# Two chained transformer layers on one core: inputs and mask laid out turned by the host, fills and loads in another order, constant matmuls in the last chain

**Profiler page.** One profiled execution on the slowest core, in us unless ns is written; L12 is line 12 of the kernel. 1 busy time (PEld: TensorE's weight loads), 2 busy tenths in 40 slices (PEclk: granted clock), 3 DMA queues, 4 the chain that ended last, 5 costly groups with the idle time before them and its releaser, 6 DMA issues.

```text
span 565.9 us, 10727 instructions
## 1 busy us (share of the span) xinstructions
PE 508.9 (90%) x3888; PEld 339.5 (60%) x3888; DVE 407.4 (72%) x1093; ACT 313.1 (55%) x633; POOL 126.4 (22%) x195
## 2 busy tenths in 40 slices
PE   3476999999999999999999999999999988999854
PEld 1343757767766776675766567565666655665433
DVE  6158557798677888578788887788697879786431
ACT  1121575565556465655666656675566676576711
POOL 8541022131033021211230310222020232112110
PEclk9998799999999999999999999999999999999986
DMA  4977055323025236145244233334234234500000
GB/s 127 131 155 138 3 70 83 44 33 44 2 31 75 31 49 83 22 42 63 49 44 49 48 40 46 45 38 59 31 40 58 40 45 47 57 11 12 12 9 10
DMA packets 48612, 28.51 MB, mean 50 GB/s; under 512 B 2200, under 2 KB 48176, under 8 KB 48560
## 3 DMA queue, kind: packets, MB, share of 16 engines
q1 hardware_dynamic: 48560, 27.82, 34.8%
HBM read 7.22 MB, written 1.05 MB: 15 GB/s over the span
## 4 chain that ended last, share of the span: by engine, by line
PE 63%; DMA 18%; DVE 6%; ACT 4%; SPq 3%; POOL 3%; issue 2%; POOLq 0%; ACTq 0%; DVEq 0%
DMA stacks<-qk_part 13%; PE bank L679 9%; PE bank L740 9%; PE bank L723 9%; PE bank L791 6%; PE bank L805 5%; PE bank L715 4%; DMA stacks<-max_rows 4%; PE bank L671 4%; PE bank L627 3%; SPq L533 3%; PE bank L754 3%; PE bank L675 2%; ACT p_sb L910 2%; DVE neg_max L976 2%
## 5 line engine op out<-in xcount | busy, mean ns | idle before, releaser
L976 DVE TENSOR_REDUCE neg_max<-bank 128x2 f32<-128x512 f32 (+1 forms) x352 | 232.3, 683 | 52.8 <-PE bank L679 51.9
L910 ACT ACTIVATE p_sb<-bank 128x512 f32<-128x512 f32 x352 | 204.1, 597 | 77.5 <-PE bank L723 72.6
L679 PE MATMUL bank<-stacks 96*128 96x256 bf16 (+1 forms) x768 | 137.5, 268 | 2.1 <-DMA stacks<-qk_part 2.1
L723 PE MATMUL bank<-stacks 128*128 128x256 bf16 (+1 forms) x768 | 133.9, 265 | 5.8 <-ACT p_sb L910 4.0
L679 PEld LDWEIGHTS bank<-stacks 96*128 96x128 bf16 x768 | 73.0, 100 | 39.3 <-issue 7.5
L723 PEld LDWEIGHTS bank<-stacks 128*128 128x128 bf16 x768 | 69.2, 98 | 41.3 <-ACT p_sb L910 10.4
L740 PE MATMUL bank<-p_sb,v_sb 128*32 128x512 f32 (+1 forms) x768 | 85.5, 562 | 2.8 <-ACT p_sb L910 2.3
L917 ACT ACTIVATE ot_sb<-bank 128x512 f32<-128x512 f32 x48 | 28.7, 597 | 71.0 <-PE bank L740 71.0
L671 PE MATMUL bank<-sm_q,ident_b 128*128 128x512 bf16 x128 | 48.6, 380 | 1.3 <-DMA stacks<-qk_part 1.3
L715 PE MATMUL bank<-sm_k,ident_b 128*128 128x512 bf16 x128 | 48.7, 380 | 0.5 <-ACT p_sb L910 0.3
L740 PEld LDWEIGHTS bank<-p_sb,v_sb 128*32 128x32 f32 x768 | 21.3, 109 | 40.1 <-issue 39.1
(11 more groups left out here) (96 smaller groups left out, 636.6 us busy)
## 6 DMA issues: line engine op xcount, KB each, us to landing
stacks<-qk_part SPq DMA_DIRECT2D x144, 128.0 KB
sm_int<-self_mask SPq DMA_DIRECT2D x8, 256.0 KB, 6.5
w_sb<-w SPq DMA_DIRECT2D x3, 512.0 KB, 7.8
x_in<-x SPq DMA_DIRECT2D x8, 128.0 KB, 4.3
ctx_in<-ctx SPq DMA_DIRECT2D x8, 128.0 KB, 4.5
out<-result SPq DMA_DIRECT2D x8, 128.0 KB, 1.8
row<-bias_row SPq DMA_DIRECT2D x1, 960.0 KB, 14.1
stacks<-max_rows SPq DMA_DIRECT2D x48, 12.0 KB
```

What stands on the lines that cost most here:

```text
L679: mm = nc.tensor.matmul(dst[:, e * keys:(e + 1) * keys], q_stack[n % 3][0:ROWS_S, h0 + e, qt * P:(qt + 1) * P], k_stack[n % 3][0:ROWS_S, h ...
L723: mm = nc.tensor.matmul(dst[:, e * qs:(e + 1) * qs], k_stack[n % 3][0:ROWS_T, h0 + e, kt * P:(kt + 1) * P], q_stack[n % 3][0:ROWS_T, h0 + ...
L910: nc.scalar.activation(p_sb[:, kt, h0:h0 + heads_in, q0:TOKENS], t_bank(n, u)[:, :].rearrange("p (h q) -> p h q", h=heads_in), ACT.Exp, sc ...
L976: nc.vector.tensor_reduce(neg_max[n % 2][:, qt, h0:h0 + heads_in], s_bank(n, u)[:, :].rearrange("p (h k) -> p h k", h=heads_in), axis=AX.X ...
```

**Old kernel.**

| | before |
|---|---|
| median of 3 runs | 565.66 us (564.23 to 567.48) |
| profiled execution, its own time | 567.62 us |
| span in the profile | 565.9 us |
| PE (TensorE matmul) busy | 508.9 us (90%) |
| DVE (VectorE) busy | 407.4 us (72%) |
| ACT (ScalarE) busy | 313.1 us (55%) |
| POOL (GpSimd) busy | 126.4 us (22%) |
| 0 to 35 us: PE busy | 15.05 us |
| 35 to 70 us: PE busy | 28.83 us |
| 70 to 505 us: PE busy | 421.14 us |
| 505 to 545 us: PE busy | 34.69 us |
| 545 to 566 us: PE busy | 9.22 us |

**Computes.**

```python
def mha(q_in, kv_in, mask):            # 16 heads of 8
    q, k, v = q_in @ Wq + bq, kv_in @ Wk + bk, kv_in @ Wv + bv
    scores = q @ k.T / sqrt(8)         # 256 x 256 for each head
    attn = softmax(where(mask, scores, -BIG))
    return (attn @ v) @ Wo + bo

# layer 0: queries x, keys and values of the context, keys j < i only, row 0 of attn set to 0
x = layer_norm(x + mha(x, ctx, causal))
x = layer_norm(x + relu(x @ W1 + b1) @ W2 + b2)
# layer 1
x = layer_norm(x + mha(x, x, self_mask))       # self_mask: 256 x 256 of each batch
x = layer_norm(x + mha(x, ctx, key_mask))
x = layer_norm(x + relu(x @ W1 + b1) @ W2 + b2)
```

**Patch.**

- The host also passes x and the context turned (features x tokens) and the self mask turned. A causal task's x and context are loaded turned into `xc_t` and no longer turned by TensorE and copied by ScalarE; the turned self mask is loaded and made into a bias by GpSimd, where TensorE had turned the bias and ScalarE copied it.
- x has a buffer for each batch, which also takes the result; two result buffers and their waits are gone.
- Stack 0 is zeroed by VectorE, stacks 1 and 2 by ScalarE. The rows of ones and v_sb are set by GpSimd for stack 0 and by VectorE for stacks 1 and 2. A part's copy into a stack waits for the zeros alone.
- The first weights are loaded in two halves, between x and the context; the large loads come one task later.
- In the last task 13 constant matmuls (128 x 512, bf16, results unused) follow the product with Wo, 2 follow the turning of x, and 3 follow the second up product, which has a bank of its own.
- AT is another table for all 24 tasks, with 1,024 steps for 1,040. In the first task v now comes before q and k.

```diff
...
 AT = [
-    {"in": 0, "a_in": 0, "part2": 0, "qk": 1, "a_qk": 1, "d_qk": 1, "part3": 1, "v": 2, "d_v": 3, "plus": 4,
-     "stack0": 4, "stack1": 5, "stack2": 6, "r": (7, 8, 9, 11, 12, 13, 14, 16, 17, 18, 19, 20), "a_turn0": 9,
-     "s": (10, 12, 13, 14, 15, 16, 18, 19, 20, 21, 23, 24), "a_turn1": 10, "rstd": 13, "tplus": 14, "e": (15,
...
+    {"v": 0, "a_qk": 0, "d_v": 0, "part2": 0, "qk": 1, "part3": 1, "stack0": 1, "d_qk": 2, "stack1": 2,
+     "a_turn0": 3, "stack2": 3, "s": (4, 5, 6, 7, 8, 9, 10, 11, 12, 13, 15, 16), "a_turn1": 4, "plus": 4, "r":
+     (6, 7, 8, 9, 10, 11, 12, 14, 15, 16, 17, 18), "e": (7, 8, 9, 10, 11, 13, 15, 17, 18, 19, 20, 21), "max0":
+     9, "load": 9, "max1": 10, "store": 10, "rstd": 12, "split0": 13, "turn0": 14, "tplus": 15, "a_pv0": 16,
...
+        def up_bank(n, half):
+            return O_BANK if n == N - 1 and half == 1 else TAIL_BANK
...
-            return after_causal[b] if l == CAUSAL else result[b % 2]
+            return after_causal[b] if l == CAUSAL else x_in[b]
...
-        SET = (5, 5, 4)
+        SET = (4, 4, 3)
 
         def constant_rows(eng, k):
 
-            for i, (what, is_) in enumerate(((stacks[k][:, :, :, :].bitcast(f32), 0.0),
-                                             (k_stack[k][96:ROWS_T].bitcast(f32), ONE_ONE),
+            eng.wait_ge(zeroed[k], 1)
+            for i, (what, is_) in enumerate(((k_stack[k][96:ROWS_T].bitcast(f32), ONE_ONE),
                                              (q_stack[k][0:1].bitcast(f32), ONE_ONE), (v_sb[k][:], 1.0),
                                              (max_part[k % 2][:, :, :, 24:TURN], 0.0))[0:SET[k]]):
                 if i:
                     eng.wait_ge(buffers_set[k], i)
                 eng.memset(what, is_).then_inc(buffers_set[k], 1)
...
-                if b >= 3:
-                    sp.wait_ge(*in_pe.upto(AT_TASK[CAUSAL, b - 3]))
-                if b >= 4:
-                    sp.wait_ge(*plus_pool.upto(AT_TASK[CAUSAL, b - 4]))
-                sp.dma_start(x_in[b % 4][:], tokens(x, b)).then_inc(x_loaded[b % 4], 16)
-                sp.dma_start(ctx_in[b % 3][:], tokens(ctx, b)).then_inc(ctx_loaded[b % 3], 16)
+                sp.dma_start(xc_t[b][:, 0, :], x_t[b, :, :]).then_inc(t_loaded[b], 16)
+                sp.dma_start(xc_t[b][:, 1, :], ctx_t[b, :, :]).then_inc(t_loaded[b], 16)
+                sp.dma_start(x_in[b][:], tokens(x, b)).then_inc(x_loaded[b], 16)
...
             def load_mask(n):
 
                 b = BATCH[n]
                 if b > 0:
                     sp.wait_ge(*mask_dve.upto(AT_TASK[SELF, b - 1]))
-                sp.dma_start(sm_int[:], self_mask[b:b + 1, :, :].rearrange("a (t p) k -> (a p) t k", p=P))\
-                    .then_inc(sm_loaded, 16)
+                    sp.wait_ge(*mask_pool.upto(AT_TASK[SELF, b - 1]))
+                sp.dma_start(sm_int[:], tokens(self_mask, b)).then_inc(sm_loaded, 16)
+                sp.dma_start(smt_int[:], tokens(self_mask_t, b)).then_inc(smt_loaded, 16)
...
-                        sp.wait_ge(buffers_set[k], SET[k])
+                        sp.wait_ge(zeroed[k], 1)
...
             def load_rest(n):
 
-                if n == 0:
+                if n == 1:
                     sp.dma_start(row[:, 3:NROW, :], row_view[:, 3:NROW, :]).then_inc(row_loaded, 16)
                     sp.dma_start(km_int[:], key_mask).then_inc(km_loaded, 16)
-                if n == 1:
+                if n == 2:
                     sp.dma_start(w1_sb[:], w1.rearrange("n i f -> i n f")).then_inc(w1_loaded, 16)
                     sp.dma_start(w2_sb[:], w2.rearrange("n (c f) o -> f n c o", f=P)).then_inc(w2_loaded, 16)
-                if n == 2:
+                if n == 3:
                     sp.dma_start(w4_sb[:, 4:4 * LAYERS, :], w4_view[:, 4:4 * LAYERS, :]).then_inc(w4_loaded, 16)
 
             row_view = bias_row.rearrange("(a n) d -> a n d", a=1).broadcast_to([P, NROW, D])
             w4_view = w4.rearrange("n i o -> i n o")
+            sp.dma_start(xc_t[0][:, 0, :], x_t[0, :, :]).then_inc(t_loaded[0], 16)
+            sp.dma_start(w4_sb[:, 0:2, :], w4_view[:, 0:2, :]).then_inc(weights0, 16)
+            sp.dma_start(xc_t[0][:, 1, :], ctx_t[0, :, :]).then_inc(t_loaded[0], 16)
+            sp.dma_start(col[:], bias_col).then_inc(col_loaded, 16)
+            sp.dma_start(w4_sb[:, 2:4, :], w4_view[:, 2:4, :]).then_inc(weights1, 16)
+            sp.dma_start(row[:, 0:3, :], row_view[:, 0:3, :]).then_inc(row_loaded, 16)
             sp.dma_start(x_in[0][:], tokens(x, 0)).then_inc(x_loaded[0], 16)
-            sp.dma_start(ctx_in[0][:], tokens(ctx, 0)).then_inc(ctx_loaded[0], 16)
-            sp.dma_start(w4_sb[:, 0:4, :], w4_view[:, 0:4, :]).then_inc(weights0, 16)
-            sp.dma_start(col[:], bias_col).then_inc(col_loaded, 16)
-            sp.dma_start(row[:, 0:3, :], row_view[:, 0:3, :]).then_inc(row_loaded, 16)
...
-                if l == CAUSAL:
-                    pe.wait_ge(x_loaded[b % 4], 16 * count_of(b, 4))
-                    mm = two_turns(TAIL_BANK, x_in[b % 4])
-                    pe.wait_ge(ctx_loaded[b % 3], 16 * count_of(b, 3))
-                    mm = two_turns(TAIL_BANK[:, TOKENS:2 * TOKENS], ctx_in[b % 3])
-                elif l == SELF:
...
+            def inputs_there(n):
+
+                if LAYER[n] == CAUSAL:
+                    pe.wait_ge(t_loaded[BATCH[n]], 32)
+                else:
+                    pe.wait_ge(*in_act.upto(n))
+
             def prep_qk(n):
 
                 bank_free("TAIL")
-                pe.wait_ge(*in_act.upto(n))
+                inputs_there(n)
                 for c, src in ((0, q_source(n)), (1, kv_source(n))):
                     mm = nc.tensor.matmul(TAIL_BANK[:, c * TOKENS:(c + 1) * TOKENS], w4_sb[:, 4 * LAYER[n] + c, :],
                                           src, start=True, stop=True)
@@ -632,24 +632,14 @@
             def prep_v(n):
 
                 bank_free("TAIL")
-                pe.wait_ge(*in_act.upto(n))
+                inputs_there(n)
+                if n == 0:
+                    pe.wait_ge(weights1, 16)
...
-            def prep_mask(n):
-
-                bank_free("TAIL")
-                pe.wait_ge(*mask_dve.upto(n))
-                for kt in range(TILES):
-                    for qt in range(TILES):
-                        mm = nc.tensor.transpose(
-                            TAIL_BANK[:, :].bitcast(bf16)[:, kt * TOKENS + qt * P:kt * TOKENS + (qt + 1) * P],
-                            sm_q[BATCH[n] % 2][:, qt, kt * P:(kt + 1) * P], ident_b[:])
-                mm.then_inc(mask_pe.sem, 1)
-                free_after["TAIL"] = mask_act.upto(n)
...
                 mm.then_inc(wo_pe.sem, 1)
                 free_after["OUT"] = ln_dve.upto(n, ADD)
+                if n == N - 1:
+                    pe.wait_ge(*s_dve.upto(n))
+                    keep_streaming(13)
...
                 two_turns(TAIL_BANK, first_norm(n)).then_inc(x_pe.sem, 1)
                 free_after["TAIL"] = x_act.upto(n)
+                if n == N - 1:
+                    keep_streaming(2)
 
             def tail_up(n, half):
 
-                bank_free("TAIL")
+                bank_free("TAIL" if n < N - 1 or half == 0 else "O")
                 pe.wait_ge(*x_act.upto(n))
                 if FFN_NO[n] == 0 and half == 0:
                     pe.wait_ge(w1_loaded, 16)
                 for c in range(2):
-                    mm = nc.tensor.matmul(TAIL_BANK[:, c * TOKENS:(c + 1) * TOKENS],
+                    mm = nc.tensor.matmul(up_bank(n, half)[:, c * TOKENS:(c + 1) * TOKENS],
                                           w1_sb[:, FFN[LAYER[n]], (2 * half + c) * P:(2 * half + c + 1) * P],
                                           x1_t[FFN_NO[n] % 2][:], start=True, stop=True)
                 mm.then_inc(up_pe.sem, 1)
-                free_after["TAIL"] = up_act.upto(n, half)
+                if n < N - 1 or half == 0:
+                    free_after["TAIL"] = up_act.upto(n, half)
+                if n == N - 1:
+                    keep_streaming(3 * half)
+
+            def keep_streaming(times):
+
+                for _ in range(times):
+                    nc.tensor.matmul(S_BANK[0][:, :], ident_b[:],
+                                     causal_q[:, :].rearrange("p (a k) -> p a k", a=1).broadcast_to([P, 4, P]),
+                                     start=True, stop=True)
...
-                l, b = ORDER[n]
                 act.wait_ge(*in_pe.upto(n))
-                if l == CAUSAL:
-                    nc.scalar.activation(xc_t[b][:, :, :].rearrange("p a t -> p (a t)"), TAIL_BANK[:, :], ACT.Copy)\
-                        .then_inc(in_act.sem, 1)
-                else:
-                    nc.scalar.activation(in_t[n % 2][:], TAIL_BANK[:, 0:TOKENS], ACT.Copy).then_inc(in_act.sem, 1)
+                nc.scalar.activation(in_t[n % 2][:], TAIL_BANK[:, 0:TOKENS], ACT.Copy).then_inc(in_act.sem, 1)
+            def zero_stacks(k):
+
```

(190 more changed lines are left out.)

31 lines of the change are left out of this document (removed), and 332 rows, old and new, of the table AT.

**After the run.** New time over old: 1.1002, so slower.

| | before | after |
|---|---|---|
| median | 566.57 us (4 runs, 564.23 to 568.33) | 624.36 us (4 runs, 618.17 to 625.91) |
| span in the profile | 565.9 us | 623.4 us |
| PE busy | 508.9 us (90%) | 520.3 us (83%) |
| PE not busy (span less busy) | 57.0 us | 103.1 us |
| mean granted clock | 0.978 | 0.944 |

The ratio is 1.1002, 95% interval 1.0915 to 1.1089: 58 us slower, where 15 us faster was forecast. The span grew by 57.5 us: 46.1 us more in which TensorE did nothing, and 11.4 us more in which it was busy.

The account below looks back on a forecast made before the run. From about 32 us to 542 us TensorE was taken to bound the kernel. Savings of 6.5 us at the start, 3.5 in the middle and 5.2 at the end summed to 15.2 us, so 550.5 us, range 543 to 558.

Parts of the forecast that it names:

- the middle: Between the two ends: transposes of x and context (2.2 us) and mask transposes (1.3 us) leave TensorE, 3.5 us less.
- the strongest way to slower: All 24 tasks, reordered: one more microsecond of TensorE wait in each would end near 574 us; chance of slower 0.04.
- Start: Before dense score reductions: without the wait on fills and v_sb they begin at about 27.5 us, not 34, 6.5 us less.
- End: Last task: clock held by constant matmuls (2.4 us up, 1.9 down), own bank skips a 0.85 us wait; about 5.2 us.

**Why the prediction was wrong.**

**The main cause.** The changed kernel is 58 us slower (624.36 us against 566.57) because its new table of the order puts a task's scores too soon after the task whose stack buffer they need. There are three stack buffers. A buffer is free after the last transposed scores of the task three before; then one queue issues six copies into it, and all have landed 13.9 to 16.2 us after the first issue. In 16 of 21 tasks the new order has only 10.5 to 14.2 us of other work for TensorE in that time, and the scores start when the last copy has landed, 14.0 to 16.9 us after the buffer was free. TensorE's waits for these copies rose from 4.6 to 60.7 us, 47.3 of them in those 16 tasks and 13.4 in the first two tasks. The time was lost in the middle: from the fourth task's first scores to the last transposed scores it took 61.9 us more than in the kernel before, while start and end together took 4.4 us less. With the order of before put back into the changed kernel, and only the mask's loads and pieces placed anew, it took 558.84 us. With three of the six copies left out under the new order it took 532.48 us, 91.9 us less; the same cut from the kernel before gave 560.75 us, 6 us less.

**The clock added to the loss.** Behind such waits TensorE runs at 1.2 GHz for a while: the same scores took 0.64 us behind a wait of 3.61 us and 0.38 before it. The mean granted clock in 210 to 280 us is 0.90, against 1.00 in the kernel before. TensorE's busy time rose by 11.4 us to 520.3 though matmuls were taken away; for the same 3,842 matmuls it is 501.8 us with the order of before put back, and 491.0 us without the waits (three copies under the new order), where nearly the whole span is granted 2.4 GHz. The Trainium skill, "TensorE: Matmul & The Clock Gate", section "HAM oscillation — how this bites in real kernels", describes this: waits for DMA between bursts of matmuls drop the clock again and again. The trace agrees: from 34 us on the granted clock is at half in 14 stretches, 72 us in all, against 4 stretches and 27 us in the kernel before.

**The step that failed.** The prediction took the middle as the sum of the matmuls removed, 3.5 us, and the new order as neutral. It named the order as the strongest way to slower, but priced it by a bare microsecond for each of 24 tasks (574 us), and gave slower a chance of 0.04. That price was not worked out from rows, though the trace and the two tables had what it needs: in the kernel before it is 14.5 us at the least from a free buffer to scores, with small waits for the copies there, and the new table could be checked for how much work it leaves in that time. Measured, the idle time at that place rose by 47.6 us over 21 tasks, 2.3 us each, and the half clock came on top.

**Start, forecast 6.5 us.** The forecast was that without the chain of fills v is written (v_sb) at 11 us, the first stack is filled at about 23, and the scores start at about 25.5, two microseconds ahead of their dense reductions. That dependence did go, but a size was wrong. v_sb came at 10.4 us, and the first task's parts of q and k were ready at 18.2. A full stack at 23 leaves 5 us for the copies behind the parts; they took 12.3. So the first scores started at 30.6 us, against 32.0 before: a gain of 1.4 us. What failed is again the length of the copies. (In the kernel before the first task's copies landed 14.4 us after its parts were ready, at 28.3 us, out of sight behind the fills.) With the order of before put back, which has q and k before v, the first scores started at 24.1 us, yet the fourth task's (83.7 us against 86.2) only 2.5 us earlier than in the kernel before.

**Middle, forecast 3.5 us.** The forecast was the time of the 44 transposes that TensorE no longer does there. Where the order is that of before, the last transposed scores come 3.9 us earlier than in the kernel before, of which 2.5 were gained by the fourth task. What the change took out of the rest of the middle gave 1.4 us and not 3.5; in the trace of the same kernel without the constant matmuls of the last task it gave 0.5, so its size is not known to better than a microsecond.

**End, forecast 5.2 us.** The total held, in part by luck. From the turning of x to the end of the down group the last task takes 6.0 us (612.15 to 618.18) where it took 11.1: 5.0 us less. The forecast had put 4.3 us of that down to the clock that the constant matmuls hold, and 0.85 to the second bank. Measured with the order of before, the constant matmuls gave 1.8 us there; without them the same piece took 7.8 us, 3.2 less than before. Of these 3.2 us, 1.7 come from the down group, which took 2.04 us instead of 3.77, and the rest from the up groups with their second bank. In the timed runs the constant matmuls do not show (558.84 us with them, 560.01 without). And in the changed kernel the new order gives 3.9 us back: x is ready at 608.3 us and is turned at 612.15, behind the up and down groups of the task before it.

**What to carry to other kernels.**

When the order of work changes, measure the longest path from a buffer that comes free to the work that needs it refilled, and count the work that the new order puts there; if it is less, each round waits. Here the waits cost 58 us net, where the matmuls taken out had been put at 3.5 us. The new order is not slow in itself: with three copies fewer, which had landed 8.6 to 9.3 us after the first issue instead of 13.9 to 16.2, the changed kernel took 532.48 us and the kernel before 560.75. How much of that difference is the order's was not measured by itself. The Trainium skill, "DMA: Bandwidth & Descriptors", section "Rules for kernel authors", says to issue a copy early and wait on it late; here, with three buffers, the issue could not come earlier, since the buffer was taken (the copies of one task were issued at 222.3 us, as soon as it was free), so only the place of the wait was free to move. A fourth buffer was not tried.

**What the hardware showed.**

- Six copies of 128 KB inside the core's memory, issued by one queue in 4.0 to 6.3 us, had all landed 10.2 to 12.3 us after the last issue began and 13.9 to 16.2 us after the first (the 16 tasks that waited for them); three such copies had landed 8.6 to 9.3 us after the first issue. The Trainium skill, "DMA: Bandwidth & Descriptors", section "Anatomy of one DMA — SWDGE (gpsimd) path", gives a fixed 2.0 us and 436 GB/s for each copy that GpSimd issues. By that, as estimates from that page, six copies take 3.8 us if their fixed parts overlap and 13.8 if they do not, and three take 2.9 or 6.9. These copies come from another queue, and the measurement decides: both times are longer. Each of these copies writes to 8 partitions; whether that is the reason was not tried.
- TensorE's 18 waits for the copies, 60.7 us in all, cost more than their sum: with three copies 63.4 us of idle time were gone, and 29.3 us of busy time with them, for the same matmuls.
- Behind a single wait of 3.6 us for a copy the next matmuls took 0.61 to 0.64 us instead of 0.38. In the last task the down group was back at full clock behind 3.56 us of up matmuls at half clock, without any constant matmuls.
